# Node lists counted in the setup and scattered by GpSimd, fillers before weights, another order in the last stage, edge lists padded to 128 rows

## The chip, the cores and the metric

The kernel runs on one core of a Trainium2 chip. TensorE multiplies matrices, VectorE and ScalarE work on rows, GpSimd does some additions and issues the indirect DMAs (gathers and scatters whose row numbers stand in an SBUF tensor), and SyncE issues the plain DMAs. The metric is the device time of one execution in microseconds (us); lower is better.

## The reference, cut to what matters

A graph has N = 10000 nodes with D = 512 features and E = 2500 edges. First an attention over the edges, with a layer norm on either side, then two graph convolutions and a last layer norm:

```
h = layernorm(x); q, k, v = h @ Wq + bq, h @ Wk + bk, h @ Wv + bv
ws[e]  = sum_heads(q[src[e]] * k[dst[e]]) * SCALE * edge_weights[e]
att    = softmax of ws over the edges with the same src
x1     = layernorm(2 x + ((segment_sum(att * v[dst], src) @ W1 + b1) @ W2 + b2))
h1     = relu(diag * (x1 @ W0_1) + segment_sum(ew * (x1 @ W1_1)[src], dst) + b1_)
h2     = relu(diag * (h1 @ W0_2) + segment_sum(ew * (h1 @ W1_2)[src], dst) + b2_)
out    = layernorm(x1 + (h2 + x1) * 0.5)
```

Only a node that is the src of an edge gets anything from the attention, and only one that is a dst gets a neighbour term.

## The kernel before, in words

Edges go in 20 tiles of T = 125 rows, nodes in chunks of P = 128 rows. Everything is in float32, each product being made of three passes over a high and a low part. Waits and semaphores are written by hand, so each engine runs its instructions in the order of the code, and an instruction that waits holds all that stand behind it on its engine. `alone` puts a no-operation ahead of an indirect DMA. The program is a row of blocks, one behind the other:

- **Setup** (0 to 58 us of the span): weights and biases are loaded and split.
- **Projection** (58 to 336): per edge tile, GpSimd gathers the rows of x of both ends into `xg` (`fetch`), the rows are normalised and turned, TensorE makes q, k and v, GpSimd multiplies q and k (`multiply`), and the row with v and the scores is scattered to its place in src order in `by_src` (`send_row`). ScalarE finds each edge's rank by comparing keys. Between the tiles a list of all nodes is made: one-hot tiles on VectorE (`count_ones`, `order_ones`), a scaled copy of one on ScalarE (`lanes`, into the tile `held`) and matmuls on TensorE (`count`, `order_nodes`). The list `node_of` puts FREE = 39 chunks of nodes without edges first, then those that are only a dst, then those that are a src.
- **Listing and softmax** (336 to 443): scans over the sorted edges find runs with equal src. Each src tile has 125 places, and a place whose node is taken already gets a "filler" node from the end of the list by a gather, `filler<-others`. Beside it the products of W1 and W2 are made (`product_w12`), and GpSimd subtracts the low parts of three weights (L890).
- **Attention** (443 to 692): per src tile the weighted sum, the products, the norm; `fetch_x` gathers x rows; `prepare_dst` on GpSimd turns the dst lists round.
- **Sums and node chunks** (692 to 852 and 1052 to 1238): sums by dst for either convolution, mixed with whole node chunks (`dense1`, `dense2`, ...), whose second product stands in one PSUM bank `mm2`.
- **Hidden** (852 to 1052): the second convolution's input for the src tiles, mixed with 12 node chunks.
- **Last** (1238 to 1511): 20 src tiles and 20 chunks of dst nodes, 40 steps r. ScalarE copies the bias into a buffer `nb` (`fill`), GpSimd gathers the neighbour terms over it (`fetch_nb`) and adds them (`add`), TensorE turns the tile and multiplies, VectorE adds and takes the statistics, ScalarE scales (`finish`), GpSimd scatters the row tile to `out` (`send`). Three row tiles are in use.

In the last stage, each engine's loop has the order in which it is written; for GpSimd and ScalarE it is

```
for k in range(-4, LAST + 4):
    last(fetch_nb, k + 4)
    last(add, k + 1)
    last(send, k - 3)
...
for k in range(-4, LAST + 4):
    last(high, k)
    last(finish, k - 3)
    last(fill, k + 4)
    last(deviation, k - 2)
```

Of the kernel before, what the change touches and what calls it, by code (L numbers as in the profile page):

```python
# [108 lines left out]
def build(nc, x, src, dst, attr, ew, node_vec, ln_g, ln_b, wq, bq, wk, bk, wv, bv, w1, b1, w2, b2,  # L109
# [8 lines left out]
    LIST0 = P * (MID - 1)  # L118
# [11 lines left out]
    others = dram("others", (P * (NC - MID + 1), 1), I32)  # L130
# [65 lines left out]
    with whole:  # L196
# [16 lines left out]
        node_of = sb("node_of", [P, NC], I32)  # L213
# [3 lines left out]
        with ExitStack() as ph:  # L217
            sb, ps = holder(ph)
            q_bias, k_bias, v_bias = (sb(f"{n}_bias", [T, D]) for n in "qkv")
            edge_i = sb("edge_i", [T, 2, ET], I32)  # L220
# [7 lines left out]
            xg = [[sb(f"xg{j}_{b}", [T, D]) for b in range(4)] for j in range(2)]  # L228
            rank_i = [sb(f"rank_i{b}", [T, 1], I32) for b in range(4)]
# [15 lines left out]
            CE, CN = 5, 4  # L245
            NCH = -(-NC // CN)
            ends_i = sb("ends_i", [T, 2 * ET], I32)
            part_i = sb("part_i", [P, NC], I32)
            end_lane, end_col = sb("end_lane", [T, 2 * ET], BF16), sb("end_col", [T, 2 * ET], BF16)
            node_i, lane_i = sb("node_i", [P, NC], I32), sb("lane_i", [P, P], I32)  # L250
            lane, lane_col = sb("lane", [P, P], BF16), sb("lane_col", [P, 1])
            valid, alone_f, used_f = sb("valid", [P, NC]), sb("alone_f", [P, NC]), sb("used_f", [P, NC])
            run_alone, run_used = sb("run_alone", [P, NC]), sb("run_used", [P, NC])
            totals, shifts = sb("totals", [P, 2]), sb("shifts", [P, 3])
            pos_lane, pos_col = sb("pos_lane", [P, NC], BF16), sb("pos_col", [P, NC], BF16)
            c_made, c_lane, c_end, c_one, c_count = (sem(f"c_{n}") for n in ("made", "lane", "end", "one", "count"))
            c_f, c_run, c_tot, c_shift, c_off, c_pos = (sem(f"c_{n}") for n in ("f", "run", "tot", "shift", "off", "pos"))
            c_eq, c_held, c_lanes, c_inv, c_node = (sem(f"c_{n}") for n in ("eq", "held", "lanes", "inv", "node"))

            def cols(j):  # L260
                return min(CN, NC - CN * j)

            def count_chunks(c):
                return range(2 * c, 2 * c + 2) if 0 <= c < 4 else ()

            def order_chunks(c):
                return range(2 * (c - 7), min(2 * (c - 7) + 2, NCH)) if c >= 7 else ()

# [4 lines left out]
            def project_gpsimd(pool, ahead):  # L273
# [21 lines left out]
                def send_row(a):  # L295
                    b, b4 = a.buf(), a.buf(4)
                    pool.wait_ge(p_row, a.t + 1)
                    alone(pool)
                    pool.indirect_dma_start(by_src, bass.IndirectOffsetOnAxis(ap=rank_i[b4][:, :], axis=0), row[b][:, :], None,  # L299
                                            bounds_check=bound["E"], oob_is_err=False).then_inc(sent_row[b4], 16)  # L300
# [10 lines left out]
                tiles(pool, step, ET, UN, after=1)  # L311
                for b4 in range(4):
                    pool.wait_ge(sent_row[b4], 16 * (ET // 4))

            def project_scalar(act, ahead):
# [29 lines left out]
                def lanes(j):  # L345
                    n = cols(j)
                    act.wait_ge(c_eq, j + 1)
                    if j >= 2:
                        act.wait_ge(c_inv, j - 1)
                    nc.scalar.activation(held[j % 2][:, 0:n, 1, :], one_col[j % 2][:, 0:n, 0:80], ACT.Copy, scale=lane_col[:, 0:1]).then_inc(c_lanes, 1)  # L350

# [4 lines left out]
                def step(a):  # L356
# [3 lines left out]
                    for j in order_chunks(a.c - 1):  # L360
                        lanes(j)
# [1373 lines left out]
        def nodes_tensor(pe, k):  # L1735
# [530 lines left out]
```

## Time and profile before

| | |
|---|---|
| three runs | 1509.44, 1509.76 (median), 1516.71 us |
| profiled execution | 1512.29 us, span 1510.5 us |
| granted TensorE clock, mean | 0.871 of full speed |
| busy: TensorE, VectorE, ScalarE, GpSimd | 1110.0, 824.2, 551.5, 781.7 us |

PE is TensorE, DVE is VectorE, ACT is ScalarE, POOL is GpSimd, SP is SyncE. A row of a timeline has the start in us, the duration in us, engine, line, operation, output and inputs, and in brackets how long the engine was idle before it and what ended that; "issue" means that it waited for nothing that the profile shows. A row of a window has start and end, then the length, and busy time and count of PE, PE's weight loads, DVE, ACT and POOL, then the granted clock, the share of the DMA engines and GB/s. A row of a tile view has the line, engine and operation, the count, the shortest, median and longest duration in ns, and the starts of the first and the last. A "waits" row names who waited for whom, the sum in us, how often, and the longest. A row of the page's groups has busy us and mean ns, then the idle time before.

### The profile page before, as it was taken

The page shows a single profiled execution, that of the slowest core. Times are in us where ns is not written, and L with a number is a line of the kernel's source. Part 1 is how long each engine was busy: PE and PEld are TensorE (multiplying, and loading weights), DVE is VectorE, ACT ScalarE, POOL GpSimd, SP SyncE. Part 2 cuts the span into 40 slices and gives each one's busy share as a digit, 9 for nine tenths or more (in the row PEclk, how much of TensorE's full clock was granted, in tenths as well). Part 3 has the DMA queues.
Part 4 walks back from the last instruction along what each step waited for, and adds up shares of the span by engine and source line. Part 5 has one row for each costly group of instructions (what it writes and reads, how often), then busy time and mean ns, then how long its engine had stood idle before and what let it go on. Part 6 is the DMA issues. An engine that isn't in the chain of part 4 may idle for free. (4 is left out here: it accounts for less than half of the span.)

```text
span 1510.5 us, 15863 instructions
## 1 busy us (share of the span) xinstructions
PE 1110.0 (73%) x4811; PEld 847.1 (56%) x4811; DVE 824.2 (55%) x1818; ACT 551.5 (37%) x913; POOL 781.7 (52%) x661
## 2 busy tenths in 40 slices
PE   2688667773628969996799588986999864666665
PEld 0467555562516847872577466764776643444544
DVE  2788655542725636661677445452776642445555
ACT  2355344422203424431344333332444432334443
POOL 4145333222977837744866434442667813555554
PEclk8799877895757989997799799998999987888888
DMA  8122111115022353335644222222445743344562
GB/s 213 44 67 69 51 48 48 28 28 137 1 43 68 91 64 110 97 117 157 179 145 145 72 67 75 69 74 69 125 131 181 233 156 88 95 112 125 159 206 82
DMA packets 106302, 153.66 MB, mean 102 GB/s; under 512 B 51324, under 2 KB 51614, under 8 KB 105968
## 3 DMA queue, kind: packets, MB, share of 16 engines
q0 software_dynamic: 57888, 79.27, 20.6%
q1 hardware_dynamic: 46965, 70.87, 15.3%
q10 hardware_dynamic: 1364, 2.50, 0.7%
q8 instruction: 40, 0.66, 0.2%
q14 instruction: 45, 0.36, 0.1%
HBM read 101.20 MB, written 66.93 MB: 111 GB/s over the span
## 5 line engine op out<-in xcount | busy, mean ns | idle before, releaser
L190 PE MATMUL n_mm<-w_slot_hi,n_hi 128*128 128x512 f32 (+1 forms) x236 | 105.2, 446 | 22.0 <-DVE n_s L1694 21.7
L190 PE MATMUL n_mm<-w_dense_hi,n_hi 128*128 128x512 f32 (+1 forms) x236 | 107.4, 455 | 11.4 <-DVE n_h L1672 9.8
L1554 POOL DMA_INDIRECT out<-n_s,node_of x39 | 40.0, 1026 | 141.9 <-ACT h_nb L1966 68.8
L190 PE MATMUL n_mm<-w_slot_lo,n_hi 128*128 128x512 f32 (+1 forms) x236 | 99.5, 422 | 0.0
L190 PE MATMUL n_mm<-w_slot_hi,n_lo 128*128 128x512 f32 (+1 forms) x236 | 99.2, 421 | 0.0
L335 ACT ACTIVATE waste<-key_row,key_col 125x2500 bf16<-125x2500 f32 x40 | 94.7, 2368 | 6.7 <-PEq L160 6.7
L190 PE MATMUL n_mm<-w_dense_lo,n_hi 128*128 128x512 f32 (+1 forms) x236 | 95.2, 404 | 0.0
L190 PE MATMUL n_mm<-w_dense_hi,n_lo 128*128 128x512 f32 (+1 forms) x236 | 95.2, 404 | 0.0
L181 PE MATMUL n_tp<-ident,n_h 128*128 128x128 f32 (+1 forms) x236 | 39.0, 291 | 62.2 <-POOL n_h L2118 62.2
L284 POOL DMA_INDIRECT xg<-in_x,edge_i x40 | 57.2, 1431 | 48.3 <-issue 48.3
L293 POOL TENSOR_TENSOR qk<-qs,ks 125x512 f32<-125x512 f32 x20 | 29.5, 1473 | 100.9 <-DVE ks L428 100.9
L1548 POOL TENSOR_TENSOR n_xs<-n_xs,half_c 128x512 f32<-128x512 f32 (+1 forms) x59 | 76.2, 1293 | 1.5 <-DMA n_xs<-in_x,node_of 0.2
L1534 POOL DMA_INDIRECT node_fields<-table,node_of x59 | 59.9, 1015 | 17.3 <-issue 17.0
L1542 POOL DMA_INDIRECT n_xs<-in_x,node_of x59 | 59.3, 1005 | 18.0 <-issue 16.5
L190 PEld LDWEIGHTS n_mm<-w_slot_hi,n_hi 128*128 128x128 f32 (+1 forms) x236 | 48.4, 205 | 35.8 <-issue 26.6
L181 PEld LDWEIGHTS n_tp<-ident,n_h 128*128 128x128 f32 (+1 forms) x236 | 28.4, 148 | 70.8 <-POOL n_h L2118 70.6
L190 PEld LDWEIGHTS n_mm<-w_dense_hi,n_hi 128*128 128x128 f32 (+1 forms) x236 | 45.8, 194 | 35.7 <-issue 26.8
L2107 POOL DMA_INDIRECT nb<-neigh,in_place x20 | 25.4, 1268 | 75.8 <-ACT nb L2137 74.9
L1822 POOL DMA_INDIRECT c_g<-z_rows,dplace x40 | 43.4, 1084 | 35.2 <-issue 35.2
L299 POOL DMA_INDIRECT by_src<-row,rank_i x20 | 24.5, 1225 | 68.8 <-DVE row L450 64.5
L1595 ACT ACTIVATE n_x<-n_xs,n_rs 128x512 f32<-128x512 f32 (+1 forms) x59 | 48.1, 816 | 32.5 <-DVE n_rs L1654 32.5
L1660 DVE TENSOR_TENSOR n_lo<-n_tp,n_hi 128x512 fp32r<-128x512 f32 (+1 forms) x59 | 40.6, 688 | 30.0 <-ACT n_hi L1603 28.9
(346 smaller groups left out, 3556.8 us busy)
## 6 DMA issues: line engine op xcount, KB each, us to landing
neigh<-c_res SPq DMA_DIRECT2D x60, 224.0 KB
x_mid<-n_x SPq DMA_DIRECT2D x19, 256.0 KB, 2.5
m_mid<-n_h SPq DMA_DIRECT2D x19, 256.0 KB, 3.0
n_xs<-x_mid SPq DMA_DIRECT2D x19, 256.0 KB
n_x<-m_mid SPq DMA_DIRECT2D x19, 256.0 KB, 5.2
vrow<-by_src SPq DMA_DIRECT2D x20, 224.0 KB
x_src<-x SPq DMA_DIRECT2D x20, 224.0 KB
z_rows<-z SPq DMA_DIRECT2D x20, 224.0 KB
```

Of the source, the lines that this page charges most:

```text
L181: last = nc.tensor.transpose(bank[:, P * k:P * k + m], rows[0:m, P * k:P * (k + 1)], ident[0:m, 0:m])
L190: last = nc.tensor.matmul(bank[0:m, :], a[:, k, 0:m], b[:, k, :], start=(n == 0), stop=(n == 3 * KC - 1))
L284: pool.indirect_dma_start(xg[j][b4][:, :], None, x, bass.IndirectOffsetOnAxis(ap=edge_i[:, j, a.t:a.t + 1], axis=0), bounds_check=bound["N ...
L293: nc.gpsimd.tensor_tensor(qk[b][:, :], qs[b][:, :], ks[b][:, :], ALU.mult).then_inc(p_qk, 1)
L335: nc.scalar.activation(waste[:, j, :], key_row[:, j, :], ACT.Sign, scale=-1.0, bias=key_col[:, j, bass.ds(a.t, 1)], accum_out=sums[:, j, b ...
L1534: self.pool.indirect_dma_start(fields[0:m, c, :], None, table_rows, bass.IndirectOffsetOnAxis(ap=node_of[0:m, c:c + 1], axis=0), bounds_ch ...
L1542: self.pool.indirect_dma_start(xs[b][0:m, :], None, x, bass.IndirectOffsetOnAxis(ap=node_of[0:m, c:c + 1], axis=0), bounds_check=self.node ...
L1548: nc.gpsimd.tensor_tensor(xs[b][0:m, :], xs[b][0:m, :], half_c[0:m, :], ALU.add).then_inc(n_y, 1)
L1554: self.pool.indirect_dma_start(out, bass.IndirectOffsetOnAxis(ap=node_of[0:m, c:c + 1], axis=0), s2[c % NS][0:m, :], None, bounds_check=se ...
L1595: nc.scalar.activation(x1s[c % 8][0:m, :], xs[c % NX][0:m, :], ACT.Identity, scale=rs[0][b][0:m, 1:2], bias=rs[0][b][0:m, 2:3])\
L1660: nc.vector.tensor_tensor(lo1[b][:, :, 0:m], chunks(tp1[:, :], m), hi1[b][:, :, 0:m].bitcast(F32), ALU.subtract)\
L1822: pool.indirect_dma_start(g[b][:, :], None, z_rows if first else z2_rows, bass.IndirectOffsetOnAxis(ap=dplace[:, 2, a.t:a.t + 1], axis=0), ...
```

## The change

**Projection and setup.** `count_ones`, `classes` and `positions` move into the setup, and so do the 40 counting matmuls. `order_ones`, `lanes` and `order_nodes` go. What was computed by them, the place of each node in the list, is used by 79 indirect scatters instead, one for each chunk of 128 nodes: GpSimd writes the node's number, 4 bytes, to `order[place]`. Three or four of them follow each tile's `send_row`. SyncE reads `node_of` back from `order` in the attention stage.

**Edge lists of 128 rows.** The lists by which `xg`, `by_src`, `xrow`, `fields_src`, `in_place`, `nb` and `out` are gathered or scattered get 128 rows instead of 125; the three more hold a number that is out of bounds, so nothing is moved for them.

**Listing.** VectorE finds the places that need a filler first, from a comparison of neighbours, and GpSimd gathers the 20 filler tiles before it subtracts the low parts of the weights.

**Node chunks, hidden, last.** `mm2` gets two PSUM banks; the hidden stage's `out_ps` goes from two to one, the sums' from three to two. In the last stage six row tiles take the place of three, `add(k + 1)` stands before `fetch_nb(k + 4)`, and `fill`, a step earlier, before `finish`.

```diff
-                tiles(pool, step, ET, UN, after=1)
+
+                def send_places(first, end):
+                    for t in range(first, end):
+                        alone(pool)
+                        pool.indirect_dma_start(order, bass.IndirectOffsetOnAxis(ap=place_i[:, t:t + 1], axis=0), node_i[:, t:t + 1], None,
+                                                bounds_check=bound["N"], oob_is_err=False).then_inc(c_list, 16)
+
+                def step_all(a):
+                    step(a)
+                    if 0 <= a.c < ET:
+                        send_places(NC * a.c // ET, NC * (a.c + 1) // ET)
+                pool.wait_ge(c_pos, 1)
+                tiles(pool, step_all, ET, UN, after=1)
                 for b4 in range(4):
                     pool.wait_ge(sent_row[b4], 16 * (ET // 4))
+                pool.wait_ge(c_list, 16 * NC)
...
-                    for j in order_chunks(a.c - 1):
-                        lanes(j)
...
-                def order_ones(j):
-
-                    b, n, t0 = j % 2, cols(j), CN * j
-                    if j >= 2:
-                        dve.wait_ge(c_inv, j - 1)
-                    nc.vector.tensor_tensor(one_col[b][:, 0:n, 0:80],
-                                            lane[:, 0:80].rearrange("p (o c) -> p o c", o=1).to_broadcast([P, n, 80]),
-                                            pos_col[:, t0:t0 + n].rearrange("p (t o) -> p t o", o=1).to_broadcast([P, n, 80]),
-                                            ALU.is_equal).then_inc(c_eq, 1)
-                    nc.vector.tensor_tensor(one_row[b][:, 0:n, :],
-                                            lane[:, :].rearrange("p (o c) -> p o c", o=1).to_broadcast([P, n, P]),
-                                            pos_lane[:, t0:t0 + n].rearrange("p (t o) -> p t o", o=1).to_broadcast([P, n, P]),
-                                            ALU.is_equal)
-                    dve.wait_ge(c_eq, j + 1)
-                    nc.vector.tensor_tensor(held[b][:, 0:n, 0, :], one_col[b][:, 0:n, 0:80],
-                                            lane[:, t0:t0 + n].rearrange("p (t o) -> p t o", o=1).to_broadcast([P, n, 80]),
-                                            ALU.mult).then_inc(c_held, 1)
...
-                def order_nodes(j):
-                    pe.wait_ge(c_held, j + 1)
-                    pe.wait_ge(c_lanes, j + 1)
-                    for i in range(cols(j)):
-                        last = nc.tensor.matmul(node_ps, one_row[j % 2][:, i, :], held[j % 2][:, i, :, :].rearrange("p v c -> p (v c)"),
-                                                start=(j == 0 and i == 0), stop=(CN * j + i == NC - 1))
-                    last.then_inc(c_inv, 1)
...
+                    edge_ends()
+                    for j in range(8):
+                        count_ones(j)
+                    classes()
                     low_part(0)
+                    positions()
...
+                    for j in range(8):
+                        count(j)
...
+                pool.wait_ge(s_pick, 6)
+                fetch_fillers(0, ET)
...
-                pool.wait_ge(s_list, 16)
-                pool.wait_ge(s_pick, 4)
-                bound = pool.to_reg(P * (NC - MID + 1) - 1)
-                for t in range(ET):
-                    alone(pool)
-                    pool.indirect_dma_start(filler[:, t:t + 1], None, others, bass.IndirectOffsetOnAxis(ap=rank_i2[:, t:t + 1], axis=0),
-                                            bounds_check=bound, oob_is_err=False).then_inc(s_fill, 16)
...
+                nc.vector.tensor_tensor(again[:, :], own[:, 0:ET], three[0:T, 440:440 + ET], ALU.is_equal).then_inc(s_own, 1)
...
+                nc.vector.tensor_copy(rank_i2[:, :], run_ends[:, :]).then_inc(s_pick, 1)
...
+                    pe.wait_ge(s_pick, 3)
                     last = nc.tensor.transpose(three[0:T, t * R:(t + 1) * R], top[:, t * T:(t + 1) * T], ident[0:R, 0:R])
...
+                def load_order():
+                    rows = order[0:REST, :]
+                    sp.dma_start(node_of[:, 0:MID - 1], rows[0:P * (MID - 1), :].rearrange("(c p) o -> p (c o)", p=P)).then_inc(a_order, 16)
+                    sp.dma_start(node_of[0:REST - P * (MID - 1), MID - 1:MID], rows[P * (MID - 1):REST, :]).then_inc(a_order, 16)
+
+                def step_all(a):
+                    step(a)
+                    if a.c == 2:
+                        load_order()
...
+                    nc.gpsimd.iota(node_src[:, :], [[0, ET]], base=FAR, channel_multiplier=0).then_inc(a_src, 1)
+                    nc.gpsimd.iota(in_place[:, :], [[0, ET]], base=FAR, channel_multiplier=0).then_inc(a_src, 1)
+                    nc.gpsimd.iota(node4[:, :], [[0, ET]], base=8 * FAR, channel_multiplier=0).then_inc(a_src, 1)
+                    pool.wait_ge(a_src, 3)
...
-                if c:
-                    pe.wait_ge(n_s, c)
-                product(mm2, hi2[b], lo2[b], dense2_w, rows_of(c)).then_inc(n_mm2, 1)
+                if c >= 2:
+                    pe.wait_ge(n_s, c - 1)
+                product(mm2[b], hi2[b], lo2[b], dense2_w, rows_of(c)).then_inc(n_mm2, 1)
...
-                    if not a.early(2):
-                        pe.wait_ge(h_z, a.t - 1)
-                    product(out_ps[b], hi[b], lo[b], conv2_w).then_inc(h_mm, 1)
+                    if not a.early(1):
+                        pe.wait_ge(h_z, a.t)
+                    product(out_ps, hi[b], lo[b], conv2_w).then_inc(h_mm, 1)
...
                 for k in range(-4, LAST + 4):
+                    last(add, k + 1)
                     last(fetch_nb, k + 4)
-                    last(add, k + 1)
                     last(send, k - 3)
...
-                for k in range(-4, LAST + 4):
+                for k in range(-5, LAST + 4):
                     last(high, k)
+                    last(fill, k + 5)
                     last(finish, k - 3)
-                    last(fill, k + 4)
                     last(deviation, k - 2)
...
```

GpSimd in the middle of the projection, before: `xg` are the gathered rows of x, `by_src` the scatter of a finished row tile.

```order
L293 TENSOR_TENSOR qk<-qs,ks 125x512
L284 DMA xg_1<-in_x,edge_i 125x512 x2
L299 DMA by_src<-row,rank_i 2500x524
L293 TENSOR_TENSOR qk<-qs,ks 125x512
L284 DMA xg_2<-in_x,edge_i 125x512 x2
```

GpSimd at the same place now; `order` is the list of nodes.

```order
L272 TENSOR_TENSOR qk<-qs,ks 125x512
L263 DMA xg_2<-in_x,edge_i 128x512 x2
L278 DMA by_src<-row,rank_i 2500x524
L294 DMA order<-node_i,place_i 10000x1 x4
L272 TENSOR_TENSOR qk<-qs,ks 125x512
```

Three or four scatters of 128 numbers now stand between a tile's send and the next tile's multiplication.

GpSimd in the listing stage, before; `w_lo`, `w_dense_lo` and `w_conv_lo` are low parts of weights.

```order
L881 IOTA place_i 125x20
L882 MEMSET last_row 125x1
L884 AFFINE_SELECT last_row<-last_row 125x1
L890 TENSOR_TENSOR w_lo<-m_all,w_hi 128x512 x4
L890 TENSOR_TENSOR w_dense_lo<-m_all,w_dense_hi 128x512 x4
L890 TENSOR_TENSOR w_conv_lo<-stage_b,w_conv_hi 128x512 x4
L897 DMA filler<-others,filler_i 125x1 x20
```

And now:

```order
L824 IOTA fill_place_i 125x20
L825 MEMSET last_row 125x1
L826 MEMSET turn 125x125
L828 AFFINE_SELECT turn<-turn 125x125
L831 AFFINE_SELECT last_row<-last_row 125x1
L839 DMA filler<-order,filler_i 125x1 x20
L847 TENSOR_TENSOR w_lo<-m_all,w_hi 128x512 x4
L847 TENSOR_TENSOR w_dense_lo<-m_all,w_dense_hi 128x512 x4
L847 TENSOR_TENSOR w_conv_lo<-stage_b,w_conv_hi 128x512 x4
```

The 20 filler gathers have moved ahead of the twelve subtractions; TensorE's `product_w12` needs `w_lo`.

GpSimd in two steps of the last stage, before; `n_h` is the sum of `add`, `nb` the buffer of `fetch_nb`.

```order
L2124 DMA out<-n_s,node_of 10000x512
L2107 DMA nb<-neigh,node_fields 128x1024
L2118 TENSOR_TENSOR n_h_1<-n_x_1,nb 128x512
L2124 DMA out<-n_s,node_of 10000x512
L2107 DMA nb<-neigh,node_fields 128x1024
L2118 TENSOR_TENSOR n_h_0<-n_x_2,nb 128x512
```

The same three kinds now; `r_s` are the added row tiles.

```order
L2101 TENSOR_TENSOR n_h_1<-n_x_1,nb 128x512
L2090 DMA nb<-neigh,node_fields 128x1024
L2107 DMA out<-r_s,node_of 10000x512
L2101 TENSOR_TENSOR n_h_0<-n_x_2,nb 128x512
L2090 DMA nb<-neigh,node_fields 128x1024
L2107 DMA out<-r_s,node_of 10000x512
```

The addition stands before the gather, which stood before it.

## Rows read from the trace of the kernel before

**Rows 1.** Windows of the listing and the last stage; columns are explained above.
```profile
336.00:443.00 107.00, 42.84 (x176) 33.81 (x176) 41.58 (x41) 16.79 (x24) 62.87 (x37) 0.62 0.25 51
1238.00:1511.00 273.00, 161.37 (x640) 120.46 (x640) 125.51 (x280) 101.61 (x160) 141.73 (x120) 0.84 0.44 125
```

**Rows 2.** Waits between 58 and 336 us: us in total, times, longest.
```profile
PE p_order L613 <- ACT held L350: 49.7, 10, 7.4
```

**Rows 3.** Timeline of GpSimd, the projection: four sends of rows.
```profile
113.09 1.22 POOL L299 DMA_INDIRECT by_src<-row,rank_i  x1 [3.27 <-DVE row L450]
121.96 1.23 POOL L299 DMA_INDIRECT by_src<-row,rank_i  x1 [0.65 <-issue]
...
173.02 1.23 POOL L299 DMA_INDIRECT by_src<-row,rank_i  x1 [3.40 <-DVE row L450]
190.10 1.23 POOL L299 DMA_INDIRECT by_src<-row,rank_i  x1 [3.41 <-DVE row L450]
```

**Rows 4.** Tile views (by_src, qk) and the page's group of xg.
```profile
L299 POOL DMA_INDIRECT by_src<-row,rank_i x20: 1212/1226/1246, 76.4 to 335.1; - x20
...
L293 POOL TENSOR_TENSOR qk<-qs,ks x20: 1282/1459/1803, 67.9 to 330.6; 125x512 f32<-125x512 f32 x20
...
L284 POOL DMA_INDIRECT xg<-in_x,edge_i x40 | 57.2, 1431 | 48.3 <-issue 48.3
```

**Rows 5.** Tile view of table: small gathers and scatters of GpSimd.
```profile
L1534 POOL DMA_INDIRECT node_fields<-table,node_of x59: 999/1011/1212, 703.3 to 1203.9; - x59
L1225 POOL DMA_INDIRECT table<-dplace x20: 984/988/1497, 560.6 to 592.7; - x20
```

**Rows 6.** Tile view of others, then the first of these gathers in GpSimd's timeline.
```profile
L897 POOL DMA_INDIRECT filler<-others,filler_i x20: 1267/1272/6316, 402.3 to 437.3; - x20
...
402.34 6.32 POOL L897 DMA_INDIRECT filler<-others,filler_i  x1 [2.20 <-issue]
```

**Rows 7.** Timeline of TensorE and VectorE in the listing stage.
```profile
361.64 2.67 PE L1024 MATMUL wide<-ident,src_fields 125*125 125x125 f32 x11 [29.07 <-DMA src_fields<-by_src]
...
384.65 0.79 PE L1058 MATMUL two_bank<-w_hi,w1t_hi 128*128 128x512 f32 x1 [6.82 <-DVE w1t_lo L939]
...
375.79 5.46 DVE L962 TENSOR_TENSOR_SCAN run<-gap,val 9x2500 f32<-9x2500 f32 x1 [0.89 <-ACT val L921]
...
384.52 5.84 DVE L972 TENSOR_TENSOR_SCAN top<-gap,run 9x2500 f32<-9x2500 f32 x1
...
402.19 5.35 DVE L992 TENSOR_TENSOR_SCAN gap<-m_all,run 8x2500 f32<-8x2500 f32 x1 [0.87 <-ACT run L930]
...
420.62 0.69 DVE L944 TENSOR_TENSOR w_attn_lo<-two_bank,w_attn_hi 128x512 fp32r<-128x512 f32 x1 [2.97 <-ACT w_attn_hi L916]
```

**Rows 8.** Attention: timeline of VectorE and GpSimd; tile view of by_src's first loads.
```profile
537.37 0.69 DVE L1392 SCALAR_TENSOR_TENSOR u<-a_attn_ps,xrow 125x512 f32<-125x512 f32 x1 [0.24 <-PE a_attn_ps L190]
...
564.53 0.69 DVE L1392 SCALAR_TENSOR_TENSOR u<-a_attn_ps,xrow 125x512 f32<-125x512 f32 x1 [16.91 <-issue]
...
523.89 3.05 POOL L1204 DMA_DIRECT2D dcol<-by_dst  x1 [0.88 <-POOL dcol L1202]
...
558.96 1.39 POOL L1182 DMA_INDIRECT xrow<-in_x,node_src  x1 [1.02 <-issue]
...
L869 SPq DMA_DIRECT2D src_fields<-by_src x2: 1432/4804/8177, 344.4 to 345.9; - x2
```

**Rows 9.** Waits between 852 and 1052 us: us in total, times, longest.
```profile
PE n_mm L190 <- DVE n_s L1694: 19.4, 11, 3.3
```

**Rows 10.** Last stage: tile view of nb, then timeline of ScalarE and GpSimd.
```profile
L2118 POOL TENSOR_TENSOR n_h<-m_all,nb x20: 1255/1268/1280, 1253.7 to 1375.7; 125x512 f32<-125x512 f32 x20
...
1428.40 1.04 ACT L2137 ACTIVATE nb<-neigh_b 128x1024 f32<-128x1024 f32 x1
...
1430.20 1.01 POOL L2107 DMA_INDIRECT nb<-neigh,node_fields  x1 [3.02 <-ACT nb L2137]
...
1480.58 1.26 POOL L2118 TENSOR_TENSOR n_h<-n_x,nb 128x512 f32<-128x512 f32 x1
```

More of the change, by code:

```diff
@@ L244, in build @@
             p_rank = [sem("p_rank_src"), sem("p_rank_dst")]
[L245 to L267, printed above, removed]
+            CE = 5
+            node_i, place_i = sb("node_i", [P, NC], I32), sb("place_i", [P, NC], I32)
+            c_made, c_pos, c_list = sem("c_made"), sem("c_pos"), sem("c_list")
             project_sems = list(part_sems)
@@ L570, in project_vector @@
                 if ahead:
                     steps_ahead(norms, *ahead, ET, UN)
-                    edge_ends()
                     return
-                dve.wait_ge(c_made, 5)
+                for b in range(2):
+                    nc.vector.memset(row[b][96:P, :], 0.0).then_inc(p_blank, 1)
                 place(Tile(None, 0, UN, ET))
-                tiles(dve, step_all, ET, UN, after=1)
+                dve.wait_ge(p_blank, 2)
+                tiles(dve, step, ET, UN, after=1)
             def project_tensor(pe, ahead):
@@ L765, in _, with count, shift_rows @@
                 def _(pe):
+                    def count(j):
+                        pe.wait_ge(c_one, j + 1)
+                        for i in range(CE):
+                            last = nc.tensor.matmul(count_ps[j // 4], one_row[j % 2][0:T, i, :], one_col[j % 2][0:T, i, 0:NC],
+                                                    start=(j % 4 == 0 and i == 0), stop=(j % 4 == 3 and i == CE - 1))
+                        last.then_inc(c_count, 1)
+                    def shift_rows():
+                        pe.wait_ge(c_made, 5)
+                        pe.wait_ge(c_tot, 2)
+                        nc.tensor.matmul(shift_ps[:, 0:2], before[:, :], totals[:, :], start=True, stop=True).then_inc(c_shift, 1)
+                        nc.tensor.matmul(shift_ps[:, 2:3], ones[:, :], totals[:, 0:1], start=True, stop=True).then_inc(c_shift, 1)
+                    for j in range(8):
+                        count(j)
                     pe.wait_ge(norm_in, 32)
@@ L782, in build @@
                 sb1, ps1 = holder(ph1)
-                row = [sb1(f"row{b}", [T, ROW]) for b in range(2)]
+                row = [sb1(f"row{b}", [P, ROW]) for b in range(2)]
                 qs, ks, qk = ([sb1(f"{n}{b}", [T, D]) for b in range(2)] for n in ("qs", "ks", "qk"))
@@ L885, in _, with fetch_fillers @@
                                         base=-(T - 1), pattern=[[0, 1]], channel_multiplier=1).then_inc(s_pos, 1)
+                bound = pool.to_reg(N - 1)
+                def fetch_fillers(first, end):
+                    for t in range(first, end):
+                        alone(pool)
+                        pool.indirect_dma_start(filler[:, t:t + 1], None, order, bass.IndirectOffsetOnAxis(ap=rank_i2[:, t:t + 1], axis=0),
+                                                bounds_check=bound, oob_is_err=False).then_inc(s_fill, 16)
+                pool.wait_ge(s_pick, 6)
+                fetch_fillers(0, ET)
                 for i, (_, w) in enumerate(loads):
@@ L1075, in _ @@
                 turn_w1(3)
[L1076 removed]
+                pe.wait_ge(s_end, 1)
                 pe.wait_ge(s_sum, 1)
@@ L1918, in build @@
             tp = [ps(f"h_tp{b}") for b in range(2)]
-            out_ps = [ps(f"h_out{b}") for b in range(2)]
+            out_ps = ps("h_out")
             h_nb, h_store = sems("h_nb", 4), sems("h_store")
```

344 lines of the change are left out of this document (165 added, 179 removed).

## Prediction

> **What bounds the kernel now.** I read the windows by stage first, then who waits for whom in each, then the timelines of the engines that wait. No one engine bounds the whole. The last stage shows it best: in 273 us TensorE is busy 161, VectorE 126, ScalarE 102 and GpSimd 142, and the listing stage has no engine busy for even 60% of its 107 us [rows 1]. So the stages are set by chains between engines, and each edit has to be priced in its own stage.
>
> In the projection TensorE waited 49.7 us, ten times, for ScalarE's `held` tile [rows 2]. The sends of row tiles show what that does: where no list work stands between tiles two sends are 8.87 us apart (113.09 to 121.96), where it does 17.08 (173.02 to 190.10) [rows 3]. From first to last, 76.4 to 335.1, 19 periods took 258.7 us, 13.6 each [rows 4]. In the last stage the additions run from 1253.7 to 1480.58, 36 steps of 6.30 us, and the timeline shows a ring: the gather at 1430.20 starts when the copy of the bias (1428.40 + 1.04) is done, having waited 3.02 us for it; the addition stands behind that gather on GpSimd, TensorE's turn waits for the addition, and ScalarE's copy stands behind work on the turned tile [rows 10]. In the listing stage the fillers' gathers end last, 437.3 + 1.27 = 438.6; the chain over VectorE and TensorE ends at 421.3 [rows 6, 7].
>
> I make the sum against the profiled execution, 1512.3 us (1.8 more than its span), which is 2.5 us over the median of the runs. A difference of 0.5%, 7.5 us, is about what a measurement of this kernel can tell from none.
>
> **Setup.** The counting goes where VectorE and TensorE wait for weights to land; it adds 16 one-hot operations and 42 small matmuls. I take 0. If the cover is gone it costs what VectorE needs for it, a few us.
>
> **Projection.** The one-hot tiles, ScalarE's copies and their matmuls go, so the other engines fall back to the period without list work, 8.87 us. GpSimd gets 79 scatters, 3.95 a tile. Their price isn't shown; the nearest rows are a scatter of 126 small rows, 0.99 us, and a gather of 128, 1.01 [rows 5]. The gap between two issues is 0.30: the 20 filler gathers took 35.0 us from first to last start, less the first one's extra 5.05, over 19 is 1.58, and one lasts 1.27 [rows 6]. So on GpSimd a tile is 1.46 for the multiplication, two gathers `xg` of 1.43 [rows 4] (1.01 if 128 rows cost as in [rows 5]), a send of 1.01, 3.95 x 0.99 for the scatters and 7 gaps of 0.30: 10.5 to 11.3 us, and I take 10.9. GpSimd becomes the bound here. Fifteen periods of 10.9 and, since there is nothing left to gather for the last four, four of 8.9: 199 us against 258.7, **-60**. Bounds: -65 with 10.5; -20 if each scatter and send costs what `xg` does now (1.43, 13 us a tile, 11 for the last four). What's behind a scatter is the next multiplication, and VectorE's scores wait for that.
>
> **Lists of 128 rows.** 125 rows cost 1.27 us to issue [rows 6], 128 rows 1.01 [rows 5]. It counts where GpSimd sets the time; I count it in the stages.
>
> **Listing.** Fields land at 361.64 [rows 7]. Fillers now need only a comparison of neighbours, some ten small operations; I take 9 us for them (3 at least, the first transposes take 2.67; 14 at most, to the first scan at 375.8). Then 20 x 1.58 = 31.6 us of gathers. These now run beside VectorE's two scans of 5.46 and 5.84 us [rows 7], and that costs: the filler gather at 402.34 took 6.32 us and lay under a scan from 402.19 to 407.54 [rows 6, 7]. I add both scans, 11.3. Behind the fillers stand the subtractions for `w_lo` (four of about 1.27, 5.1 us), and TensorE's first `product_w12` waits for `w_lo` with all that stands behind it. It would start at 361.6 + 9 + 31.6 + 11.3 + 5.1 = 418.6, where it started at 384.65 [rows 7]. From the end of the second scan (390.36) to the end of the chain (421.31) was 31 us; with some 5 for the product and less the 3 of ScalarE's last wait: 451.6, against 438.6, **+13**. Bounds: -4 (no issue blocked, comparison done in 3 us: 434) to +20 (14 us and 2 more for blocked subtractions).
>
> The Trainium skill speaks against this move (SBUF — State Buffer, section "SBUF: two separate sides"): a DMA issued from GpSimd can't get its descriptors written while VectorE holds the port that the two share, and waits to the end of that operation. The trace agrees where it shows a scan, 6.32 us for 1.27 [rows 6]; it doesn't for VectorE's work at large, since none of 59 gathers in the node chunks took over 1.21 us [rows 5]. By the rule the term is +13, without it +2.
>
> **Attention.** Its start is set by GpSimd's issues: VectorE's u goes from 537.37 to 564.53, with 16.9 us idle, since the gather of x at 558.96 stands behind `prepare_dst` [rows 8]. Some 28 gathers ahead of that become 0.26 us shorter, 7.3, less 1 for three fills of lists: **-6**. SyncE's load of `node_of`, 7,500 pieces of 4 bytes, stands ahead of later loads of v. 2,500 pieces of `by_src` issued from 344.4 landed by 361.64 [rows 7, 8], so at most 3 x 17 = 52 us; four tiles ahead give about 40 of cover. Bounds -8 to +10, and I take it as hidden.
>
> **Sums, hidden.** In the hidden stage TensorE waited 19.4 us, 11 times, for the total that frees `mm2` [rows 9]. A second bank takes that away. `out_ps` has one bank now, so the next product waits for ScalarE's copy; where a node chunk stands between, it's done. I take **-14**, bounds -19 to -5. In the sums I take nothing: no such wait is among the longer ones.
>
> **Last.** `add` no longer stands behind a gather that waits for a copy, and the copy comes a step earlier, so the ring opens. What's left per step: GpSimd 1.27 + 1.01 + 1.01 and two or three gaps of 0.30, 3.9 to 4.2; TensorE 161.37 / 40 = 4.03 at a granted clock of 0.84; VectorE 3.14; ScalarE 2.54 [rows 1, 5, 10]. I take 4.2: 36 x (6.30 - 4.2) = **-75**. Bounds: 3.9, GpSimd alone, -86; 5.3, if each turn still waits out an addition (4.03 + 1.27), -36.
>
> **Sum.** -60 + 13 - 6 - 14 - 75 = -142: 1512.3 - 142 = **1370**.
>
> **The rivals.**
> - *The last stage stays in step with the additions.* TensorE's turn stands ahead of a product, so a late addition holds both: 5.3 us a step, 39 us more, 1409. For it speaks that TensorE needs 4.03 of the 4.2 as it is. Against it, GpSimd has nothing to wait for ahead of `add`. 0.15.
> - *The listing is free.* Fillers aren't blocked by the scans: +2 rather than +13, 1359. For it: 59 gathers never over 1.21 [rows 5]; against it the 6.32. 0.12.
> - *The scatters are as dear as `xg`,* which meets VectorE's work in the same stage (1.43 against 1.01): the projection gains 20, 1410. For it: same stage, same engines; against it: `by_src`, in the same stage, varies only from 1.21 to 1.25 us [rows 4]. 0.12.
> - *Slower: scatters of single numbers.* One mechanism: each of the 79 costs what GpSimd's transfer of single elements cost, 3.05 us at 523.89 [rows 8], and with its gap 3.35 instead of 1.29. That is 163 us more, 1533. It decides from 142 / 79 = 1.8 us more, 3.1 each. Against it: the 126-row scatter of 0.99, which also moves small rows. 0.05.
>
> **How the numbers follow.** Forecast 0.56, rivals 0.15, 0.12, 0.12 and 0.05. The range reaches over 1359 and 1410 with the bounds of the terms about them: 1338 (the projection at -65, the last stage at -86, the listing near -4) to 1428 (one of the two costly cases with load and listing at their upper ends). What is over 1428, a pair of rivals or the last, and under 1338 I give 2 in 10. Faster by over 0.5%: all but the last, 0.95. In the last, within 0.5% 0.02, slower 0.03.
>
> **What would show it.** In the profile after: sends of `by_src` some 10.9 us apart, GpSimd without waits between; scatters to `order` of about 1.0 us. Fillers from about 371, the longest of them under a scan, `product_w12` near 419 less the projection's gain. The u of tile 8 some 6 us earlier. TensorE's waits for L1694's successor gone. Additions 4.2 us apart. The prediction is wrong if scatters cost over 1.5 us, if the listing stage grows by over 20 us, or if the additions stay over 5 us apart.

## The result, and the profile after

The changed kernel takes 1300.84 us (median of 4; 1296.5 to 1301.8) against 1511.28 for the kernel before: ratio 0.8597, 95% interval 0.8566 to 0.8628. 1370 was forecast with a range of 1338 to 1428; the direction was right, the size wasn't, and the time lies under the range. The profiled execution has a span of 1300.0 us.

By stages, cut at the first or last start of a row that both traces have (first product of q, last send of a row, copy of the fillers, first gather of a sum, first and last copy of the hidden result, first copy into `nb`):

| stretch | before | after | difference | forecast |
|---|---|---|---|---|
| start to first product of q | 57.6 | 47.2 | -10.4 | 0 |
| to the last send | 277.5 | 211.2 | -66.3 | -60 |
| listing, to the copy of the fillers | 107.8 | 104.7 | -3.1 | +13 |
| attention, to the first gather of a sum | 252.1 | 247.6 | -4.5 | -6 |
| first sum | 179.5 | 178.8 | -0.7 | 0 |
| hidden, first to last copy | 168.6 | 139.7 | -28.9 | -14 |
| second sum | 196.4 | 195.4 | -1.0 | 0 |
| last | 271.0 | 175.4 | -95.6 | -75 |
| sum | 1510.5 | 1300.0 | -210.5 | -142 |

Four stretches are some 10 to 20 us better than forecast; the other four are within 7 us of it.

The projection, GpSimd's timeline over one period and the tile views of the sends and of the scatters; these answer to [rows 3, 4, 5]:

```profile
122.23 1.31 POOL L272 TENSOR_TENSOR qk<-qs,ks 125x512 f32<-125x512 f32 x1
123.69 1.08 POOL L263 DMA_INDIRECT xg<-in_x,edge_i  x1 [0.16 <-issue]
125.08 1.26 POOL L263 DMA_INDIRECT xg<-in_x,edge_i  x1 [0.30 <-issue]
126.64 1.01 POOL L278 DMA_INDIRECT by_src<-row,rank_i  x1 [0.31 <-issue]
127.96 0.98 POOL L294 DMA_INDIRECT order<-node_i,place_i  x1 [0.31 <-issue]
...
L278 POOL DMA_INDIRECT by_src<-row,rank_i x20: 1004/1007/1017, 63.4 to 258.4; - x20
...
L294 POOL DMA_INDIRECT order<-node_i,place_i x79: 966/971/1015, 50.8 to 254.4; - x79
```

GpSimd goes from instruction to instruction with the 0.30 us of an issue between them. A send takes 1.01 us, a scatter 0.97; the sends run from 63.4 to 258.4, 19 periods of 10.26 where 13.6 stood, and where I had 10.9 for fifteen and 8.9 for four, 10.5 on average. The first fourteen are 10.55 apart, the last five from 10.05 to 9.11.

The listing stage, GpSimd's and VectorE's timelines, then one of its waits; these answer to [rows 6, 7]:

```profile
271.19 0.18 DVE L897 CAST place_f<-fill_place_i 125x20 f32<-125x20 int32 x1 [13.56 <-DMA src_fields<-by_src]
...
288.10 5.35 DVE L928 TENSOR_TENSOR_SCAN run<-gap,val 9x2500 f32<-9x2500 f32 x1 [2.51 <-ACT val L870]
295.61 5.34 DVE L938 TENSOR_TENSOR_SCAN top<-gap,run 9x2500 f32<-9x2500 f32 x1
...
289.38 5.14 POOL L839 DMA_INDIRECT filler<-order,filler_i  x1 [0.30 <-issue]
296.52 5.50 POOL L839 DMA_INDIRECT filler<-order,filler_i  x1 [0.30 <-issue]
319.55 1.26 POOL L839 DMA_INDIRECT filler<-order,filler_i  x1 [0.30 <-issue]
...
PE two_bank L1021 <- POOL w_lo L847: 35.4, 1, 35.4
```

The mechanism is the forecast one. Two gathers of 5.14 and 5.50 us lie under the scans from 288.10 and 295.61, and each ends 1.07 us after its scan. That agrees with what the Trainium skill says of the port that VectorE and GpSimd share (SBUF — State Buffer, "SBUF: two separate sides"): a DMA issued from GpSimd waits there for the end of VectorE's operation, though the operation named there is a float32 copy and not a scan. The fillers end at 320.8, and TensorE waits 35.4 us for `w_lo`. From the landing of the fields to the end of the fillers it is 49.6 us; I had 9 + 31.6 + 11.3 = 51.9. But the fields land 12.8 us after the last send began, and 26.5 before: that isn't in the forecast.

The hidden stage: TensorE's timeline in a step before, then in the same step after, then windows (busy us of PE, its loads, DVE, ACT, POOL, then granted clock, DMA share, GB/s): the step before, the 2.6 us behind its wait, and the step after. These go with [rows 9]:

```profile
897.13 0.76 PE L190 MATMUL n_mm<-w_slot_hi,n_hi 128*128 128x512 f32 x1 [3.33 <-DVE n_s L1694]
897.70 0.63 PE L190 MATMUL n_mm<-w_slot_lo,n_hi 128*128 128x512 f32 x1
```

```profile
807.25 0.48 PE L189 MATMUL n_mm<-w_slot_hi,n_hi 128*128 128x512 f32 x1
807.56 0.39 PE L189 MATMUL n_mm<-w_slot_lo,n_hi 128*128 128x512 f32 x1
```

```profile
889.50:904.30 14.80, 11.46 (x50) 8.88 (x49) 6.35 (x15) 4.53 (x9) 5.61 (x5) 0.88 0.19 59
...
897.20:899.80 2.60, 2.60 (x6) 2.05 (x7) 1.26 (x3) 0.00 (x0) 2.27 (x3) 0.50 0.16 28
```

```profile
803.20:813.10 9.90, 9.90 (x50) 7.84 (x49) 6.35 (x15) 4.53 (x9) 4.22 (x5) 1.00 0.19 60
```

Before, TensorE waits 3.33 us for the total that frees the bank, and the matmuls behind the wait take 0.63 us instead of 0.40. The granted clock of the 2.6 us behind the wait is 0.50, the lower level (1.2 GHz), and that of the step 0.88. After, there is no wait, the clock is 1.00, and the step takes 9.9 us instead of 14.8. So 4.9 us were saved where 3.3 were waited. By the starts of the copies, four steps of the stage fell from between 14.5 and 16.2 us to 9.9 or 10.0, and seven from 10.2 or 9.9 to 8.9 (one to 9.4).

The last stage, GpSimd's timeline over one step and the tile view of the additions; these answer to [rows 10]:

```profile
1215.09 1.29 POOL L2101 TENSOR_TENSOR n_h<-n_x,nb 128x512 f32<-128x512 f32 x1
1216.54 1.03 POOL L2090 DMA_INDIRECT nb<-neigh,node_fields  x1 [0.16 <-issue]
1217.88 1.01 POOL L2107 DMA_INDIRECT out<-n_s,node_src  x1 [0.30 <-issue]
1218.92 1.29 POOL L2101 TENSOR_TENSOR n_h<-n_x,nb 128x512 f32<-128x512 f32 x1
...
L2101 POOL TENSOR_TENSOR n_h<-m_all,nb x20: 1256/1298/1316, 1133.4 to 1203.7; 125x512 f32<-125x512 f32 x20
...
1133.40:1277.70 144.30, 129.96 (x601) 97.26 (x601) 112.55 (x254) 91.10 (x144) 123.93 (x111) 0.97 0.65 211
```

GpSimd is the bound: 1.29 + 1.03 + 1.01 and gaps of 0.16, 0.30 and 0.03 are 3.8 us a step, with no wait among them. Over the 39 steps it is 3.70 on average, where I took 4.2. TensorE is busy 130 us with 601 matmuls in the 144 of these steps, at a granted clock of 0.97. For the 16 matmuls of a step that is 3.46 us, not the 4.03 that I read at 0.84, so TensorE is not far behind GpSimd.

### The profile page after: what moved, and what is told of

Read it like the earlier page. It is cut to its first block and busy times, and to the rows that moved or that the text cites. A ratio compares the mean times of both kernels' runs of the same rounds, so it can differ in the third digit from the quotient of the medians.

```text
span 1300.0 us, 15679 instructions
## 1 busy us (share of the span) xinstructions
PE 1059.4 (81%) x4736; PEld 806.7 (62%) x4736; DVE 772.4 (59%) x1760; ACT 542.8 (42%) x893; POOL 799.7 (62%) x747
## 5 line engine op out<-in xcount | busy, mean ns | idle before, releaser
L189 PE MATMUL n_mm<-w_dense_hi,n_hi 128*128 128x512 f32 (+1 forms) x236 | 106.7, 452 | 12.4 <-DVE n_h L1648 10.5
L189 PE MATMUL n_mm<-w_slot_hi,n_hi 128*128 128x512 f32 (+1 forms) x276 | 115.6, 419 | 0.0
L189 PE MATMUL n_mm<-w_slot_lo,n_hi 128*128 128x512 f32 (+1 forms) x276 | 109.7, 397 | 0.0
L189 PE MATMUL n_mm<-w_slot_hi,n_lo 128*128 128x512 f32 (+1 forms) x276 | 109.5, 397 | 0.0
L294 POOL DMA_INDIRECT order<-node_i,place_i x79 | 76.9, 974 | 24.1 <-issue 24.1
L263 POOL DMA_INDIRECT xg<-in_x,edge_i x40 | 47.8, 1196 | 36.8 <-SPq L729 27.1
L1561 ACT ACTIVATE n_rs<-n_mv,eps 128x1 f32<-128x1 f32 (+1 forms) x59 | 17.3, 293 | 105.6 <-DVE n_mv L1618 105.5
L189 PEld LDWEIGHTS n_mm<-w_slot_hi,n_lo 128*128 128x128 f32 (+1 forms) x276 | 52.0, 188 | 12.9
L1848 DVE SCALAR_TENSOR_TENSOR c_res<-c_sum,neigh_b 126x512 f32<-126x512 f32 x40 | 27.7, 692 | 52.3 <-issue 28.5
L189 PEld LDWEIGHTS n_mm<-w_slot_hi,n_hi 128*128 128x128 f32 (+1 forms) x276 | 52.3, 190 | 9.6
L189 PEld LDWEIGHTS n_mm<-w_slot_lo,n_hi 128*128 128x128 f32 (+1 forms) x276 | 52.3, 190 | 9.5
```

Of the source, the lines that this page charges most:

```text
L189: last = nc.tensor.matmul(bank[0:m, :], a[:, k, 0:m], b[:, k, :], start=(n == 0), stop=(n == 3 * KC - 1))
L263: pool.indirect_dma_start(xg[j][b4][:, :], None, x, bass.IndirectOffsetOnAxis(ap=edge_i[:, j, a.t:a.t + 1], axis=0), bounds_check=bound["N ...
L294: pool.indirect_dma_start(order, bass.IndirectOffsetOnAxis(ap=place_i[:, t:t + 1], axis=0), node_i[:, t:t + 1], None, bounds_check=bound[" ...
```

## The experiments

All of them start from the changed kernel. Runs 1, 2, 3, 5, 6 and 7 were timed once each. The changed kernel's own times lie between 1296.5 and 1301.8 us, so a difference of under 5 us in a total says nothing by itself; times within stretches are from the same cuts as above.

**1. The gathers of x with lists of 125 rows.**

```diff
-pool.indirect_dma_start(xg[j][b4][:, :], None, x,
-                        bass.IndirectOffsetOnAxis(ap=edge_i[:, j, a.t:a.t + 1], axis=0),
+pool.indirect_dma_start(xg[j][b4][0:T, :], None, x,
+                        bass.IndirectOffsetOnAxis(ap=edge_i[0:T, j, a.t:a.t + 1], axis=0),
```

> Only the gathers of x in the setup and the projection go back to lists of 125 rows. Theory (a 125-row list lands later and loads the DMA engines more than a 128-row one, 5.8 against 3.5 us to landing in the two traces, and this held up the weights in the setup): the third weight is ready about 6 us later (ScalarE's w_attn_hi ended near 30 in the changed kernel, 36 before), the first product of q (at 47.2 us in the changed kernel, 57.5 before) moves to 54 to 58, and the projection grows by 2 x 0.26 us for each of some 15 tiles that GpSimd sets, 8 us; 1314 to 1320 us in all. Rival (the setup got shorter by the order of VectorE's work or of SyncE's loads, not by the lists): the first product stays within 2 us of 47.2, and the kernel takes 1306 to 1310.

1315.14 us: the first product of q goes from 47.2 to 55.5, and the sends take 203.1 us instead of 195.0. The size is that of the theory, but its middle isn't. The third weight is ready as in the changed kernel; what is late are the biases, which SyncE loads behind the weights. The timeline of ScalarE and VectorE in this run, and the DMA queue of the indirect transfers from 0 to 47 us (packets, MB, share of 16 engines), of the changed kernel and of this run:

```profile
27.57 2.56 ACT L558 ACTIVATE w_attn_hi<-stage,gain 128x512 fp32r<-128x512 f32 x4 [5.87 <-DMA stage<-in_L_gnn_Wv]
...
41.25 0.69 DVE L660 TENSOR_TENSOR q_bias<-bias_ps,q_bias 125x512 f32<-125x512 f32 x1 [8.34 <-DMA v_bias<-in_L_gnn_bv]
```

```profile
q0 software_dynamic: 640, 2.05, 11.0%
```

```profile
q0 software_dynamic: 1792, 2.06, 18.8%
```

The same eight gathers make 1792 packets with 125 rows and 640 with 128, 224 and 80 each, and take 18.8% of the engines' time instead of 11.0% for the same bytes. VectorE waits until 41.25 for the biases, and it ran through to 32.69 in the changed kernel.

**2. All other lists with 125 rows.**

```diff
-pool.indirect_dma_start(by_src, bass.IndirectOffsetOnAxis(ap=rank_i[:, a.t:a.t + 1], axis=0), row[b][:, :], None,
+pool.indirect_dma_start(by_src, bass.IndirectOffsetOnAxis(ap=rank_i[0:T, a.t:a.t + 1], axis=0), row[b][0:T, :], None,
...
-    return P if of_src(r) else rows_of(mid(r))
+    return T if of_src(r) else rows_of(mid(r))
```

(and so for `xrow`, `fields_src`, `in_place`, `hnb` and the lists of `out`.)

> All padded lists but that of x in the projection go back to 125 rows. Theory (shorter issues and earlier landings count where GpSimd or a landing sets the time): the last stage starts its first addition 14 us after the first copy of the bias as before (8.8 in the changed kernel), each of its 20 src steps costs 0.4 to 0.5 us more on GpSimd, which sets the step at 3.8 us, 9 us; attention gets 6 us longer, projection 4 us; the hidden stage stays at 140 us from first to last copy of its result, since TensorE has no wait there; 1322 to 1330 us in all. Rival (the 128-row lists also gave the hidden stage its gain): the hidden stage goes back by 5 us or more.

1337.60 us, more than expected: the sends cost 8.1 us (203.1 instead of 195.0), the fields land 3.9 later after the last send, the attention's first to last u takes 218.5 instead of 208.3, the last stage's first addition comes 3.6 later after the first copy, and its 39 steps cost 9.0. The hidden stage stays at 139.7, so its gain isn't the lists'. A send's tile view of this run, with the time from issue to landing:

```profile
L278 POOL DMA_INDIRECT by_src<-row,rank_i x20: 1224/1232/1246, 63.4 to 266.5; - x20
DMA to landing us min/median/max: 5.3/5.6/6.0
```

A send of 125 rows takes 1.23 us to issue and 5.6 to land; with 128 rows it's 1.01 and 2.9. My price for the lists was the issue alone.

**3. The old store ahead of the fields.**

```diff
+sp.dma_start(others.rearrange("(c p) o -> p (c o)", p=P), node_of[:, MID - 21:MID]).then_inc(s_list, 16)
 for rows in PARTS:
     sp.dma_start(near[rows, :, :], by_src[:, WS:ROW].rearrange("(t p) f -> p t f", p=T)[rows, :, :]).then_inc(s_in, 16)
```

(GpSimd makes stand-in numbers for it beforehand and waits for the store ahead of the fillers; nothing reads what is stored.)

> The listing stage's old store of 21 columns of single numbers (2688 pieces of 4 bytes) is put back ahead of the load of the fields on SyncE; what it stores isn't used. Theory (this store held up the fields: they landed 26.5 us after the last send began before, 12.6 after): the fields land 11 to 15 us later, and with them the whole listing stage; 1311 to 1316 us. Rival (the fields landed sooner since the last rows of by_src land sooner, 2.9 instead of 5.5 us, or for another reason): the landing moves by under 4 us and the kernel stays within 1300 to 1305.

1313.31 us. The fields land 25.6 us after the last send began, 12.8 later than without the store, and the whole stage with them; in the kernel before the same instruction came after 26.6. The first instruction that waits for the fields, in this run's tile view of its output, and its wait:

```profile
L903 DVE CAST place_f<-fill_place_i x1: 177/177/177, 282.7 to 282.7; 125x20 f32<-125x20 int32 x1
  DMA src_fields<-by_src: 26.3, 1
```

So it was the store of 2688 single numbers, which the change took away with `others`, and I had not priced that line.

**4. The first weight ahead of the fillers.**

```diff
-pool.wait_ge(s_pick, 6)
-fetch_fillers(0, ET)
 for i, (_, w) in enumerate(loads):
+    if i == 1:
+        pool.wait_ge(s_pick, 6)
+        fetch_fillers(0, ET)
     pool.wait_ge(s_hi, i + 1)
```

> GpSimd subtracts the low part of the first weight ahead of the fillers, the other two behind them. Theory (TensorE's 35.4 us wait for it in the listing stage sets the stage's end): the first subtraction is done near 281, product_w12 starts near 291 instead of 326, GpSimd's last subtraction ends near 337 as now, and the stage ends there instead of at 361: 1275 to 1282 us. Rival (the scans and the softmax behind them set the end anyhow): under 8 us are gained, 1293 or more.

1282.31 us (median of 4, 1278.68 to 1285.1; ratio to the kernel before 0.8471, 0.8453 to 0.849); the profiled span is 1276.9. TensorE's and GpSimd's timelines of this run:

```profile
295.35 0.80 PE L1022 MATMUL two_bank<-w_hi,w1t_hi 128*128 128x512 f32 x1 [6.08 <-DVE w1t_lo L889]
...
274.66 4.93 POOL L848 TENSOR_TENSOR w_lo<-m_all,w_hi 128x512 fp32r<-128x512 f32 x4 [9.13 <-ACT w_hi L855]
333.10 4.91 POOL L848 TENSOR_TENSOR w_conv_lo<-stage_b,w_conv_hi 128x512 fp32r<-128x512 f32 x4
```

`product_w12` starts at 295.35 and waits for its left factor, no longer for `w_lo`; GpSimd's last subtraction now ends the stage at 338. Last send to fillers' copy is 85.0 us instead of 104.7, so the serial chain that the forecast had found cost 20 us.

**5. The old order in the last stage, and 6. three row tiles in it.**

```diff
-    last(add, k + 1)
     last(fetch_nb, k + 4)
+    last(add, k + 1)
...
-for k in range(-5, LAST + 4):
+for k in range(-4, LAST + 4):
     last(high, k)
-    last(fill, k + 5)
     last(finish, k - 3)
+    last(fill, k + 4)
```

```diff
-NO = 6
+NO = 3
...
-                dve.wait_ge(r_blank, NO - NS)
```

(The wait goes since there are no further tiles to blank.)

> Only the order in the last stage goes back: the gather ahead of the addition on GpSimd, the copy of the bias behind the scaling and a step later on ScalarE. Six row tiles and 128-row lists stay. Theory (the ring of gather, addition, turn and copy set the step): additions 5.9 to 6.3 us apart again, 80 to 100 us more than the changed kernel, 1380 to 1400. Rival (three row tiles, whose scatters VectorE waited for, were what held the steps): 4.5 us or less, under 1335.

> Only the six row tiles of the last stage go back to three; the new order stays. Theory (the order opened the ring; with three tiles the total of a step waits for the scatter issued two steps earlier, which lands some 4 us after its issue): additions 3.8 to 4.6 us apart, 0 to 30 us more, 1300 to 1335. Rival (the tiles were what counted): 6 us apart, 1385 or more.

1388.24 and 1305.36 us. The additions of the two runs:

```profile
L2101 POOL TENSOR_TENSOR n_h<-m_all,nb x20: 1256/1269/1276, 1133.6 to 1248.9; 125x512 f32<-125x512 f32 x20
L2101 POOL TENSOR_TENSOR n_h<-n_x,nb x20: 1262/1271/1318, 1255.4 to 1364.1; 128x512 f32<-128x512 f32 x19, 76x512 f32<-76x512 f32 x1
```

```profile
L2101 POOL TENSOR_TENSOR n_h<-m_all,nb x20: 1255/1300/1315, 1131.3 to 1201.8; 125x512 f32<-125x512 f32 x20
L2101 POOL TENSOR_TENSOR n_h<-n_x,nb x20: 1286/1298/1314, 1205.7 to 1280.1; 128x512 f32<-128x512 f32 x19, 76x512 f32<-76x512 f32 x1
```

With the old order the 39 steps take 230.5 us, 5.91 each; with three tiles 148.8, 3.82 each. The order gave 86 us and the tiles 4.5; the same 39 steps took 144.1 to 144.9 us in the five runs that leave this stage as it is (1, 3, 4, 8 and 9). Run 5 puts back the order of GpSimd and that of ScalarE together, so it doesn't tell them apart.

**7. One bank for the second product, two for the hidden result.**

```diff
-mm2 = [ps(f"n_mm2_{b}") for b in range(2)]
+mm2 = [ps("n_mm2")] * 2
...
-if c >= 2:
-    pe.wait_ge(n_s, c - 1)
+if c:
+    pe.wait_ge(n_s, c)
...
-out_ps = ps("h_out")
+out_ps = [ps(f"h_out{b}") for b in range(2)]
```

> One PSUM bank for the node chunks' second product and two for the hidden stage's result, as before. Theory (the wait of TensorE for that bank costs its own length and the matmuls at the lower clock level behind it, 0.63 instead of 0.40 us): first to last copy of the hidden result 165 to 170 us instead of 139.7, with five steps near 14.8 us and a granted clock of 0.93 to 0.97 in the stage; 1325 to 1332 us. Rival (only the waits' own length counts, the 128-row lists gave the rest): 152 to 160 us, 1312 to 1320.

1329.21 us. The copies of the hidden result, TensorE's wait, and the window of the stage (granted clock behind the busy times):

```profile
L1956 ACT ACTIVATE h_z<-h_out x20: 575/597/598, 788.2 to 955.4; 125x512 f32<-125x512 f32 x20
...
PE n_mm L189 <- DVE n_s L1670: 19.4, 11, 3.3
...
788.20:955.40 167.20, 143.07 (x653) 111.20 (x650) 79.87 (x184) 62.05 (x125) 63.08 (x59) 0.96 0.23 70
```

The same window in the changed kernel:

```profile
789.50:929.20 139.70, 136.33 (x652) 106.97 (x650) 79.86 (x184) 62.09 (x125) 63.10 (x59) 1.00 0.28 84
```

167.2 us instead of 139.7: 27.5 us, of which 19.4 are the wait itself. TensorE is busy 143 us at a granted clock of 0.96; in the changed kernel it's 136 at 1.00 for the same work. With the 128-row lists in place the loss is nearly all of the 28.9. The run puts back both changes of banks, so it gives their price together. (The long steps are four, as before, not the five that I expected.)

**8. and 9. Scatters in the setup, with the order of run 4.** In 8, 17 of the scatters are issued in the setup; in 9, 11, and the fillers' lists have 128 rows.

```diff
 nc.gpsimd.iota(key_row[:, 1, :].bitcast(I32), [[1, E]], base=-CENTRE, channel_multiplier=0).then_inc(number_made[1], 1)
+pool.wait_ge(c_pos, 1)
+send_places(pool, bound, 0, AHEAD)
...
-send_places(NC * a.c // ET, NC * (a.c + 1) // ET)
+send_places(pool, bound, AHEAD + (NC - AHEAD) * a.c // ET, AHEAD + (NC - AHEAD) * (a.c + 1) // ET)
```

> With the first weight's subtraction ahead of the fillers as in the run before, 17 of the 79 scatters are issued in the setup, where GpSimd is idle from 21 to 48 us; the rest are spread over the 20 tiles. Theory (GpSimd sets the projection's period, each scatter with its gap 1.28 us): the sends of rows come 9.1 to 9.4 us apart instead of 10.3, 16 to 21 us less, 1258 to 1267 us. Rival (the period is set elsewhere, or the scatters hold up the gathers in the setup): less than 8 us gained, 1274 or more.

> The first weight's subtraction ahead of the fillers, 11 scatters in the setup instead of 17 (GpSimd issued the 17 until 48.7 us and so held the end of the setup), and the fillers' lists padded to 128 rows. Theory: the first product of q is back at 45 to 47 us (51.8 with 17), the projection lies between that with 17 and with none ahead (180.8 and 195.0), near 185, and the 20 gathers of fillers cost 20 x 0.26 us less in the listing stage, which GpSimd ends: 1260 to 1267 us. Rival (the setup's end moved for another reason, the listing stage is ended by the softmax): 1270 us or more.

Run 8 takes 1272.17 us (median of 4, 1271.8 to 1273.37; ratio 0.8388, 0.8374 to 0.8402), 10 less than run 4 and not the 16 to 21 expected. The sends take 180.9 us instead of 195.0, 9.52 a period, but the first product of q is 4.6 us later than in the changed kernel. GpSimd's timeline of run 8 and the sends of run 9:

```profile
42.19 2.69 POOL L257 DMA_INDIRECT order<-node_i,place_i  x1 [0.30 <-issue]
47.75 0.97 POOL L257 DMA_INDIRECT order<-node_i,place_i  x1 [0.30 <-issue]
...
52.78 1.05 POOL L271 DMA_INDIRECT xg<-in_x,edge_i  x1 [4.06 <-SPq L733]
```

```profile
L286 POOL DMA_INDIRECT by_src<-row,rank_i x20: 1000/1004/1008, 63.1 to 245.0; - x20
```

GpSimd's wait for the rows in run 8, from 63 to 259 us (total, times, longest):

```profile
POOL by_src L286 <- DVE row L431: 19.6, 13, 2.6
```

The last of the 17 is issued at 48.7, and the next stage begins behind it. In the projection 13 of the 20 sends then wait for VectorE's rows, 19.6 us in all (6 sends and 12.2 us in the changed kernel), so GpSimd no longer sets the period alone, as the theory had it. With 11 the first product is at 47.0, the sends still take 181.9, and the listing stage is 4 us shorter with the shorter gathers: 1264.18 us (median of 4, 1263.92 to 1266.07; ratio 0.835, 0.8331 to 0.8369). This version beats the changed kernel by 37 us.

## Why the prediction was wrong

- **Projection**, -60 forecast, -63.7 from first to last send: right, by its own price. GpSimd became the bound at 10.26 us a tile, and a scatter cost 0.97. (The upper bound has a slip: with all scatters, sends and gathers at 1.43 a tile is 13.5 us, not 13, and the last four 10.0, not 11, so -16 and not -20. Nothing hung on it.)
- **Attention and the sums**, -6 and 0 forecast, -4.5, -0.7 and -1.0: the size is right, in the attention partly by luck. SyncE's load of the list was hidden, since nearly all its packets fell between 400 and 410 us and VectorE waited for v only at the start of the stage, 2.2 us. GpSimd came to `prepare_dst` 5.5 us sooner after the fillers' copy (I had some 6), but sat idle 16.66 us ahead of its third load, where it was 13.05 before. What it waited for there the profile doesn't show. On the other side I had priced the issue of shorter gathers and not that they land sooner: run 2, with the old lists, takes 10.5 us more in this stage. SyncE's queue in the changed kernel from 400 to 410 us (packets, MB, share), then that third load before and after:

```profile
q1 hardware_dynamic: 7981, 0.80, 66.4%
```

```profile
543.36 2.98 POOL L1206 DMA_DIRECT2D dnext<-by_dst  x1 [13.05 <-issue]
```

```profile
461.34 2.98 POOL L1181 DMA_DIRECT2D dnext<-by_dst  x1 [16.66 <-issue]
```

- **Last**, -75 forecast, -95.6: the mechanism was right (run 5: the order is 86 us), the term was mis-sized. The failed step is "What's left per step: GpSimd ... 3.9 to 4.2; TensorE 161.37 / 40 = 4.03 at a granted clock of 0.84". GpSimd's gaps are 0.16, 0.30 and 0.03, not three of 0.30, and TensorE's 4.03 was a price at the clock of a kernel that waits; without the waits the clock was 0.97 and the price 3.46. GpSimd's 3.70 a step was left, where I took 4.2. That is 0.50 us x 36 steps, 18 us, less some 3 since the last three steps, 2.8 us each before, take 3.7 now. Another 5.4 came from the first addition, 8.8 us after the first copy instead of 14.2; run 2, with the old lists, gives back 3.6 of them.
- **Listing**, +13 forecast, -3.1: the chain that I priced was there (run 4 takes it away, 20 us), but the step "Fields land at 361.64" took the landing as unchanged against the last send. The removed store gave 12.8 us (run 3). Counted from the landing to the fillers' copy, the stage grew from 81.3 us to 91.9, 10.6 where I had 13. That the whole came out near the +2 of the rival *The listing is free* is chance: its condition, gathers that the scans don't block, was not met.
- **Hidden**, -14 forecast, -28.9: the failed step is "A second bank takes that away", which priced the wait at its own length. Run 7 shows the rest: of 27.5 us lost, 19.4 are waits and 6.7 are matmuls that take longer, since the long waits put those behind them at the lower clock level (4.9 us saved for 3.3 waited in the step shown). The single bank of `out_ps`, for which I took 5 us off, made TensorE wait 3.2 us in all.
- **Setup**, 0 forecast, -10.4: I priced only what the move of the counting adds. The gathers of x in the setup share the DMA engines with the loads that VectorE waits for; run 1 gives 8.3 of the 10.4 back. What the other 2 us are stays open; with the same setup the first product of q came between 45.8 and 47.3 us in the traces.

Of the rivals none came by its mechanism. The fillers were blocked by the scans, the scatters weren't dear, and the additions came 3.70 us apart. The range failed because its bounds took the state of the kernel before, its clock, its landings and its DMA load, as fixed. The four large errors (10, 16, 15 and 21 us) all go the same way, and I had treated the terms' errors as if they would cancel.

## What to carry to other kernels

When a change takes waits away, price the engine that is left at the clock level of an undisturbed stretch, and a wait of TensorE at its length plus the slow matmuls behind it. List what a removed line loads on a queue or on the DMA engines, even a store that nobody seems to wait for, and ask who stands behind it. And where gathers stand ahead of subtractions on one in-order engine, put the piece that another engine waits for first: that, with scatters in idle time of the setup and lists of 128 rows for the fillers, gave another 37 us here.

## What was not expected of the hardware

A gather or scatter by a list of 125 rows takes longer to issue than one of 128 (1.23 against 1.01 us for the sends), about twice as long to land (5.6 against 2.9), and makes 224 packets instead of 80 (gathers of x in the setup). Padding the lists with numbers out of bounds was worth 14 us in run 1 and 36 in run 2, and the bytes show that nothing is moved for the three more rows: 2.05 MB for eight gathers, which is 125 rows of 2 KB each, and 2.06 without the padding. The Trainium skill has a rule that bears on it (DMA: Bandwidth & Descriptors, section "Why a DMA increments its semaphore by 16 and not by 1"): a transfer is spread over the largest number of engines up to 16 that divides the slowest dimension of both its sides, with an exception measured for some direct copies from GpSimd. By that rule, as an estimate, 125 rows get 5 engines and 128 rows 16. The landing times agree in direction; no view here shows the engines one by one. I had not weighed that rule against this change.

And one store of 2688 single numbers held the load behind it on the same queue for 12.8 us (run 3).
